# ScalarE rounds the first-layer weights, GpSimd's additions are spread out, and the row maxima go at three banks in every step

## What was changed

It does four things. ScalarE makes the high parts of the first-layer weights of zones 1 to 5 (it made zone 0's before), behind the third unit of the zone ahead; GpSimd made them before, and keeps the low parts. GpSimd's work on the rotated keys and queries of the second batch moves: the two additions from behind units 6 and 7 to 6 and 8, the two low parts (and ScalarE's high parts for them) from behind 9 and 11 to 12 and 15. The 364 banks of the 128-step loop are dealt out as four in step 0 and three in each of steps 1 to 120; before, 300 of them went at 3.06 in the mean over steps 0 to 97 (a four among the threes about every sixteen steps), and the last 64 at 2.78 in the mean over steps 98 to 120. The turn of half 13, the last that is turned on VectorE, goes behind bank 1 of the next quad instead of bank 3.

```diff
-TURN_BEHIND = [TB * (h + 1) + 2 if TB * (h + 1) + 2 < LEAD else TB * (h + 1) for h in range(2 * GROUPS - 2)]
-MAX_STEPS, PACE_STEPS = 121, 98
+TURN_BEHIND = [(TB * (h + 1) + 2 if TB * (h + 1) + 2 < LEAD else TB * (h + 1), GJ - 1) for h in range(2 * GROUPS - 3)]
+TURN_BEHIND.append((TB * (2 * GROUPS - 2), 1))
+MAX_STEPS = 121
@@ max_slots
-    own = GJ * 2 * TB
     def up_to(n):
-        if n <= PACE_STEPS:
-            return GJ * LEAD - (-n * (GJ * (QUADS - LEAD) - own) // PACE_STEPS)
-        return GJ * QUADS - own + min(own, -(-(n - PACE_STEPS) * own // (MAX_STEPS - PACE_STEPS)))
+        return min(GJ * LEAD + (3 * n + 1 if n else 0), GJ * QUADS)
@@
-ADD_AT, LOW_AT = (6, 7), (9, 11)
+ADD_AT, LOW_AT = (6, 8), (12, 15)
@@ GpSimd, wa_zone
-                if e:
-                    pool.wait_ge(raw_in[par], 32 * (e // 2 + 1))
-                    if e >= 2:
-                        pool.wait_ge(g1_done, UZ * (e - 1))
-                        pool.sem_inc(pool_waited, 1)
-                    nc.gpsimd.tensor_copy(waH[:, par, :], wa_raw[:, par, :]).then_inc(wah_done, 1)
                 pool.wait_ge(wah_done, e + 1)
+                if e >= 2:
+                    pool.sem_inc(pool_waited, 1)
+                    pool.wait_ge(g1_done, UZ * (e - 1))
@@ ScalarE
+            def wa_high(e):
+                par = e % 2
+                act.wait_ge(raw_in[par], 32 * (e // 2 + 1))
+                if e >= 2:
+                    act.wait_ge(g1_done, UZ * (e - 1))
+                nc.scalar.activation(waH[:, par, :], wa_raw[:, par, :], ACT.Copy).then_inc(wah_done, 1)
@@
             for n in range(UNITS):
                 gelu(n)
+                if n % UZ == 2 and n // UZ + 1 < PICKS:
+                    wa_high(n // UZ + 1)
@@ VectorE, reduce_slot
-                if k < GJ - 1:
-                    return
+                if k == GJ - 1:
+                    maxima_end(t, k, x)
+                if (t, k) in TURN_BEHIND:
+                    turn_half(TURN_BEHIND.index((t, k)))
```

More of the change, by code:

```diff
@@ L969, in reduce_slot, with maxima_end @@
                                         ps[:, SLOT_BANK[x], :], AX.X, ALU.max).then_inc(slot_read, 1)
-                if k < GJ - 1:
-                    return
+                if k == GJ - 1:
+                    maxima_end(t, k, x)
+                if (t, k) in TURN_BEHIND:
+                    turn_half(TURN_BEHIND.index((t, k)))
+                if (t, k) in QUARTER_BEHIND:
+                    quarter_out(QUARTER_BEHIND.index((t, k)))
+                if (t, k) == (QUADS - 1, GJ - 1):
+                    quarter_out(3)
+            def maxima_end(t, k, x):
                 if (t, k) in QUARTER_ENDS:
@@ L986, in reduce_slot @@
                                             negate=True).then_inc(neg_f_done, 1)
[L987 to L992, removed]
             def quarter_out(q):
```

## What the kernel has to compute

```python
xn = layernorm(x)
# attention: q, k are rotated (rope); 16 sub-heads of width 8, values of 8 heads of width 16
scores = einsum('bhtd,bhsd->bhts', q, k)
probs  = softmax(scores)                       # needs the maximum of every row of scores
diff   = probs[:, :, 0] - lam * probs[:, :, 1]
attn   = einsum('bhts,bhsd->bhtd', diff, v)
attn   = attn * rsqrt(mean(attn*attn) + 1e-5) * (1 - LAMBDA_INIT)
# feed-forward: a router picks 3 of 8 zones per batch
for e in picked:  zone_outputs += (gelu(xn @ Wa[e]) @ Wb[e]) * w[e]
out = x + attn @ Wo.T + xn + zone_outputs
```

## The kernel as it stood

| what | value |
|---|---|
| time, median of 3 | 427.82 us |
| the profiled execution's own time | 429.14 us |
| its span | 427.4 us |
| TensorE (PE) busy | 411.4 us (96%) |
| VectorE (DVE) busy | 379.1 us (89%) |
| ScalarE (ACT) busy | 341.4 us (80%) |
| GpSimd (POOL) busy | 145.7 us (34%) |
| maxima of banks, L968 on VectorE, 512 of them | 320.4 us busy |
| exponentials, L853 on ScalarE, 256 of them | 245.3 us busy |

### Its profile

The page is one execution under the profiler, slowest core; times in us unless marked ns, Lnnn a source line. Parts: engine busy times, 40 slices in busy tenths (PEclk is TensorE's granted clock), DMA queues, the critical chain, the costliest instruction groups (busy, mean ns, idle before and its releaser), DMA issues.

```text
span 427.4 us, 7702 instructions
## 1 busy us (share of the span) xinstructions
PE 411.4 (96%) x2733; PEld 188.7 (44%) x2733; DVE 379.1 (89%) x730; ACT 341.4 (80%) x443; POOL 145.7 (34%) x192
## 2 busy tenths in 40 slices
PE   7999999999999999999999999999999999999996
PEld 5654555656664333333333333333333333335544
DVE  5887889999999799999999999999999999888575
ACT  3776666665654799889899989989999999989993
POOL 2358999888864401111020110320103302420000
PEclk9999999999999899999999999999999999999999
DMA  8733658340000240020002054000000000000003
GB/s 263 309 100 115 231 191 222 58 150 0 4 0 2 56 192 2 3 100 3 0 3 100 2 135 65 3 2 2 2 3 2 3 0 3 1 4 2 2 2 98
DMA packets 30319, 25.99 MB, mean 61 GB/s; under 512 B 20266, under 2 KB 24554, under 8 KB 30026
## 3 DMA queue, kind: packets, MB, share of 16 engines
q1 hardware_dynamic: 29832, 25.36, 19.5%
q10 hardware_dynamic: 450, 0.15, 0.1%
HBM read 14.49 MB, written 8.65 MB: 54 GB/s over the span
## 4 chain that ended last, share of the span: by engine, by line
PE 73%; DVE 10%; ACT 7%; issue 5%; POOL 3%; DMA 1%; ACTq 0%; POOLq 0%
PE ps L1416 22%; PE ps L1379 16%; PE ps L1280 12%; ACT E L853 5%; DVE part_max L968 5%; PE ps L1344 4%; PE ps L1211 3%; PE ps L1407 3%; PE ps L1213 3%; PE ps L1212 2%; PE ps L1345 2%; PE ps L1346 2%; POOL hL L586 2%; PE ps L1397 2%; PE ps L1371 1%
## 5 line engine op out<-in xcount | busy, mean ns | idle before, releaser
L968 DVE TENSOR_REDUCE part_max<-ps 128x1 f32<-128x512 f32 x512 | 320.4, 680 | 28.2 <-PE ps L1280 22.7
L853 ACT ACTIVATE E<-ps 128x1024 f32<-128x1024 f32 x256 | 245.3, 1029 | 30.7 <-PE ps L1379 27.5
L1416 PE MATMUL ps<-E,Vg 128*32 128x512 f32 x896 | 120.3, 609 | 0.0
L1280 PE MATMUL ps<-K,Q 32*128 32x512 f32 x384 | 103.9, 466 | 0.7 <-DVE part_max L968 0.4
L1379 PE MATMUL ps<-Q,K 32*128 32x512 f32 x320 | 71.0, 492 | 2.2 <-ACT E L853 1.4
L586 POOL TENSOR_TENSOR hL<-h,hH 128x512 fp32r<-128x512 f32 x48 | 61.4, 1286 | 13.1 <-ACT hH L814 11.3
L1379 PEld LDWEIGHTS ps<-Q,K 32*128 32x128 f32 x320 | 28.8, 183 | 83.2 <-ACT E L853 71.3
L812 ACT ACTIVATE h<-ps 128x512 f32<-128x512 f32 x48 | 28.7, 597 | 34.3 <-PE ps L1213 23.4
L1280 PEld LDWEIGHTS ps<-K,Q 32*128 32x128 f32 x384 | 44.7, 183 | 23.4 <-DVE part_max L968 17.2
L641 POOL TENSOR_TENSOR U<-AT,rsum 128x256 f32<-128x256 f32 x15 | 9.3, 621 | 102.8 <-DVE rsum L1094 102.8
L1280 PE MATMUL ps<-xnL,xnH 32*128 32x512 f32 x128 | 41.8, 453 | 0.9 <-DVE part_max L968 0.7
(11 more groups left out here) (170 smaller groups left out, 404.1 us busy)
## 6 DMA issues: line engine op xcount, KB each, us to landing
K<-k_scr SPq DMA_DIRECT2D x5, 512.0 KB, 3.8
Q<-q_scr SPq DMA_DIRECT2D x5, 512.0 KB, 4.9
tab<-in_tables SPq DMA_DIRECT2D x2, 1024.0 KB, 10.4
wa_raw<-in_wa SPq DMA_DIRECT2D x6, 256.0 KB, 3.0
wb_raw<-in_wb SPq DMA_DIRECT2D x6, 256.0 KB, 3.2
Q<-max_turned SPq DMA_DIRECT2D x80, 2.0 KB
X<-in_x SPq DMA_DIRECT2D x2, 512.0 KB, 5.9
k_scr<-V SPq DMA_DIRECT2D x2, 512.0 KB, 12.0
```

Source lines behind the costliest of these rows:

```text
L853: nc.scalar.activation(E[:, par, 2 * jj:2 * jj + 2, :].rearrange("p j t -> p (j t)"), ps[:, 2 * jj:2 * jj + 2, :].rearrange("p j t -> p (j ...
L968: nc.vector.tensor_reduce(part_max[:, tile // FC % 2, j * FC + tile % FC, sh:sh + 1], ps[:, SLOT_BANK[x], :], AX.X, ALU.max).then_inc(slot ...
L1280: mm(ps[:, SLOT_BANK[x], :], Qs[g % KQ_BUFS][strip(j), tile % TB * P:(tile % TB + 1) * P], Ks[g % KQ_BUFS][strip(j), sh * BANK:(sh + 1) * ...
L1416: last = mm(ps[QUAD * j:QUAD * (j + 1), B_PV, :], Vg[:, par, st, j // 2, :], E[:, s % 2, k, :], start=(st == 0), stop=(st == TB - 1), skip ...
```

## Timing with the edit

About level: a run takes 0.42% less time than it did.

The changed kernel takes 426.8 us (median of 20 runs, 425.93 to 427.88) where the kernel before took 428.88 us (427.71 to 429.94). The ratio is 0.9958, with a 95% interval of 0.9948 to 0.9968: 0.42% or about 1.8 us faster. The medians differ by 2.1 us: the executions of either kernel fall into two groups about 1.2 us apart by their mean granted clock (for the changed kernel ten at 0.998 or more, median 426.25 us, and ten at 0.994 to 0.996, 427.49 us), so that a median shifts with how many fall in each. The profiled execution took 425.93 us, with a span of 424.1 us.

The account below looks back on a forecast made before the run. The prediction took GpSimd's low parts to hold the first units and VectorE to pace the long loop. Its terms, 427.8 - 1.2 - 2.5 + 1.5, gave 425.6 us; it predicted 425.7 us, range 423.2 to 428.3 us.

Parts of the forecast that it names:

- relieving GpSimd: First stretch: weight copies (0.61 us each) off GpSimd and rotated rows' low parts behind the first twelve units gain 1.2 us.
- the even pace: Long loop: 3.00 banks a step for 3.06 saves 3.7 us, fuller last steps take back 1.2 us; net 2.5 us less.
- a late turn: Half 13, long loop: turned one step, about 2.1 us, later, so its scores wait 1.5 us.
- VectorE sets the pace, and 0.06 bank less in each of 98 steps saves 3.7 us: Long loop: VectorE busy 38.87 of 40 us; a maximum costs 0.626 us, so 0.038 us saved a step.
- way to slower: Long loop bound by TensorE-ScalarE exchange: even pace brings nothing, turn costs 2.1 us, last steps 1 us or more; 429.5 us; slower 0.17.
- The fuller last steps take back 1.2 us: Last 23 steps: 0.14 us more work each, 3.2 us; VectorE idle 2.3 of 15 us, so only 1.2 us lost.

## Review

### Why the prediction came out right, and where its reasons did not

The forecast was 425.7 us, 2.1 us less than before, as a sum of three terms: 1.2 us from relieving GpSimd, 2.5 us net from the even pace, 1.5 us lost to a late turn. Measured were 426.8 us (range forecast 423.2 to 428.3) and 1.8 us less; the forecast set out from 427.82 us, the median of three runs, and twenty gave 428.88 us. The total was right; of its reasons one was wrong and one half wrong. Its closeness is in part luck: the forecast gains were 1.1 us too high (3.7 and 1.2 us against 2.8 and 1.04) and the forecast losses 0.7 us too high (1.2 and 1.5 us against 0.84 and 1.17).

**The main cause is the end of the steps with four banks.** A bank is a block of scores whose row maxima VectorE takes; about three are dealt to each of the 128 steps of the long loop. With the new dealing of banks and the new turn alone the kernel gained 0.24% (ratio 0.9976, 0.9964 to 0.9988), and between steps 4 and 96 it gained 2.65 us. The ring that TensorE fills for the maxima has three places. The fourth bank of a step waited 0.85 us for VectorE to read the first, and the product with the values and the next scores waited behind it on TensorE, so that ScalarE stood idle for 0.86 us. With three banks in the mean but five fours and five twos among them, the kernel took 430.37 us, 3.2 us more than the changed one by the ratios of both to the kernel before, and 3.1 us stood between steps 16 and 96: 0.6 us for each pair.

**"VectorE sets the pace, and 0.06 bank less in each of 98 steps saves 3.7 us" failed.** The step of the prediction counted banks by their mean and gave each its 0.626 us, in whatever step it stood; that the fours pass through a ring of three it named, but gave no price. If the count by the mean held, the uneven dealing with the same mean would have cost nothing. It cost 3.1 us, and steps with two banks were no shorter than with three (8.34 against 8.35 us for four of them). So VectorE does not set the pace of a step with three banks, although it is busy for 38.27 of 40 us there: three maxima are 1.88 us of a step of 2.09 us. That the exchange of scores and exponentials between TensorE and ScalarE sets it is argued, not isolated by a run: from 140 to 345 us TensorE's weight loads for the scores stood idle for 88.8 us in all, waiting for an exponential. The prediction had this exchange as its way to slower, with no gain from an even pace; but the gain came all the same, since a fourth bank costs beside it. The size was off too: the kernel before makes 300 banks in these 98 steps and the changed one 295, not 294, which by the prediction's own price is 3.1 us. That this is near the 2.8 us measured up to step 103 is luck, as a fourth bank happens to cost the kernel about as much as VectorE's time for it.

**"The fuller last steps take back 1.2 us" was right in direction, and its size was 0.84 us.** This was read from the starts of steps 104 and 127 and not isolated by a run.

**"The late turn makes the scores of its half wait 1.5 us" was right in mechanism, and its size was 1.17 us.** The turn is VectorE's transpose of the row maxima of a half (8 of the 128 steps), which eight small DMAs then write into Q for the half's scores. The last one came 2.2 us later in the loop than before (4.33 us ahead of step 103's second exponential instead of 6.56), and 1.0 us of that was slack: from turn to scores there were 6.81 us before and 5.82 us in the changed kernel. The weight load waited 1.88 us for the DMAs, of which 0.84 us is the usual gap. With the turn two banks later still, the wait was 3.05 us and the step came 1.2 us later; with it six banks later, the wait was 5.92 us. So the turn was on the path. Putting it behind the second bank instead of the fourth kept 2.8 us by the medians: 1.2 us are the wait, and the rest goes with TensorE's half clock, which then showed in eleven of 12 executions instead of ten of 20. The one execution without it took 427.56 us, 1.3 us above the median of the changed kernel's executions without it, 426.25 us.

**"Taking the weight copies off GpSimd and putting the low parts of the rotated rows behind the first twelve units gains 1.2 us" was right in sum and wrong in half of its reason.** The change of the first stretch (48 units) alone was worth 0.21% (ratio 0.9979), 1.04 us at step 0 of the long loop in the whole change's profile, and 1.2 us counted from the first GELU. With the five weight copies back on GpSimd and the additions still spread, the kernel took 426.3 us and step 0's second exponential began at the same 137.81 us. So what was moved made all of it, and the trace puts it down to the low parts of the rotated rows, 1.29 us each, that went from behind units 9 and 11 to 12 and 15: up to unit 9 the GELUs of both kernels keep step within 0.02 us (but for unit 3), though an addition had moved from unit 7 to 8; the changed kernel is 1.3 us ahead at unit 10 and 1.9 us at units 15 to 17. Then the units go at 2.02 us each in both, with VectorE busy for 18.8 of 20 us, and 1.2 us stay. The copies' share, 0.7 us at units 15 to 17, was gone a few units later, where another limit took over.

### What to carry to other kernels

Where an in-order engine fills a ring for another, do not deal the work out by its mean: no step should ask for more than the ring holds, as the excess waits for a reader and all behind it waits too, while a lighter step gives almost nothing back if another chain sets its length. When a pace is changed, follow each deadline that hangs on it (here a turn and eight DMAs, 5.8 us from turn to scores, which left 1.0 us of slack before) and count its slack before and after. And to relieve a full engine, move what nobody waits for out of the units in which it is the limit; what is taken off it there matters only if the units after are not bound by another engine.

### What the runs showed of the hardware that was not expected

A wait of TensorE can cost about 1 us more than itself, through its clock. In the profile with a weight load's wait of 1.88 us at step 104 the granted clock stayed at 1.00 (2.4 GHz). With waits of 3.05 and 5.92 us at the same place (TensorE itself without a matmul for 2.14 and 5.01 us) it stood at its half level, 1.2 GHz, from 360.0 us, 0.9 us after the scores had begun, to 363.4 us, and from 359.9 us, within the wait, to 366.8 us; the steps behind lost 0.9 and 1.3 us more. Each of the two was profiled once, but the timed executions go the same way: the mean granted clock was below 0.998 in ten of the changed kernel's 20, in eleven of 12 with the wait of 3.05 us and in five of five with that of 5.92 us. The Trainium skill, page "TensorE: Matmul & The Clock Gate", section "What's actually happening", says that "the default state is throttled, and activity releases the throttle"; the two waits agree.

The half clock also comes without such a wait, in about every second execution: of 35 executions of the kernel before, 17 had a mean clock of 0.995 or 0.996, and their median was 429.37 us against 428.17 us for the other 18. A mean of 0.996 over 425 us is about 3.4 us at the half level, and the traces show such stretches in different places. The profile of the kernel before had 3.4 us from 141.4 us on, worth 1.4 us, with no wait of TensorE ahead of it that the changed kernel did not have as well. The kernel with the uneven dealing had 3.4 us from 132.3 us on, where TensorE had been busy for 5.70 of the 6 us before:

```profile
126.00:132.00 6.00, 5.70 (x22) 2.92 (x23) 5.86 (x11) 3.79 (x7) 4.28 (x6) 1.00 0.00 0
132.00:136.00 4.00, 4.00 (x12) 2.42 (x12) 2.90 (x6) 0.00 (x0) 0.00 (x0) 0.57 0.02 4
```

The cause of these stretches stays open.
